# Whole 128x128 products for a 5x1 grouped convolution, with the result brought to its layout by transfers

## The chip, the core and the metric

One core of a Trainium2 chip runs the whole program. The metric is the device time of one execution in microseconds (us). The engines are TensorE (PE, with its weight loads as PEld), VectorE (DVE), ScalarE (ACT), GpSimd (POOL) and SyncE (SP); SP, ACT and POOL can issue DMA transfers.

## The reference, cut to what matters

Input x is 16 images of 128 channels, 32x32, f32. Two residual blocks follow one another; the change lies in the first.

```python
x = x + L0(_gn(x), p1, p3, p4, p5, p6)     # the change is in here
x = x + L1(_gn(x), conv_w, gamma, beta)

def L0(x, p1, p3, p4, p5, p6):
    t1 = einsum('nchw,he->ncew', x, p1)                      # 32 rows -> e = 16 rows
    t3 = conv(t1, p3, 9x9, groups = c)                       # depthwise
    t4 = conv(t3, p4, 5x1, groups = c // 4)                  # 4 channels in, 4 out
    t5 = einsum('ncew,ewf->ncf', t4, p5[:, :, 0, :])
    t6 = conv(t5, p6, 1x3, groups = c)
    out = einsum('ncf,nfp->ncp', t6, rows_shifted(x))        # f = 3 * 128
```

The group normalisation `_gn` of the first block is not applied to x: everything up to t5 is linear, so the kernel runs it on x itself and on a 17th image of ones, and corrects with the mean and the factor of each group later.

## The kernel before

All 16 images stay in SBUF (`x_sb`). The stages are these.

- **t1** (L683 to L688, L504 to L518, L365): DVE transposes each image into `xa`, two buffers in turn; PE makes t1 of it (`t1_product`, 2 products of 512 columns, the first of the 17 for the image of ones); ACT copies it to `t1_all`. The transpose of image n waits for `t1_mm` n.
- **The loop of eight steps r** (32 x 4 channel groups, one of four channels in each of four 32-partition blocks b per step). On PE `convolve(r)` (L520) is followed by `mix_product(r-1)` (L538). `convolve` is the 9x9 convolution: 80 products on 32x32 tiles with 272 or 238 columns into the 4 banks `ps_t3`. ACT copies them to `t3_sb` (L396), after which `convolve(r+1)` may start. `mix_product` is the 5x1 convolution: 4 b x 4 co x 4 jl = 64 products of 128 rows x 32 output columns with 68 moving columns each. Cut so small, they put d (that is t4) into `ps_d` straight in the layout that t5 wants, output column jl in partition block jl. ACT rounds d to its high part (`d_high`, L384, two casts a step), DVE takes the low part (`d_low`, L690, four subtractions a step), both reading `ps_d` and writing `d_split`. `mix_product(r)` waits for `d_low(r-1)` by halves. An f32 product is two records in the trace.
- **SP** in step r (L258): wait for `convolve(r-2)`, issue taps r; wait for `mix_product(r-2)`, issue mix r. At r = 3 it also issues p5 (768 KB) and w. So taps r+1 goes out directly behind mix r.
- **After the loop**: PE computes the group averages (L566) ahead of `mix_product(7)`; DVE turns them into `gst`, POOL takes a power (L311), DVE makes `rs1` and a6 (L724 to L728), ACT makes g1 of image 0 (L425). PE runs `keep_clock(WARM)`: 12 filler products of 384 columns whose result nobody reads (L588), then `t5_product(0)` to `(2)`, which wait for the last `d_low`. ACT's `middle_of_u(0)` (L412) takes t5(0), DVE completes u, PE transposes it (L614), and `out_product(0)` begins the loop over the 16 images, on which the second block follows at two images' distance.
- **w forms**: `w_det` on ACT at r = 6 (L403), six small operations on POOL (L295), `w_hi` on ACT behind `d_high(7)` (L410), `w_lo` on POOL (L344).

Of the kernel before, what the change touches and what calls it, by code (L numbers as in the profile page):

```python
# [22 lines left out]
F32R = mybir.dt.float32r  # L23
# [15 lines left out]
R, B = 8, 4  # L39
JC, JL = 4, 4  # L40
# [5 lines left out]
WARM, WARM_LAST = 12, 3  # L46
# [8 lines left out]
P5_RAW_AT, P5_AT, W_DET_AT = 3, 5, 6  # L55


def build(nc, x, p1_blk_in, taps_in, mix_in, p5_in, p6, w_in, gamma, beta, out):
    ctx = ExitStack()
    with ctx:  # L60
# [46 lines left out]
        def at_quads(first, used):  # L107

            cursor[0] = region_t + used
            assert cursor[0] <= region_t + first * one_quad  # L110

        def free_behind(last):
            assert cursor[0] <= region_t + last * one_quad

        cursor[0] = region_t
        p5_raw = put("p5_raw", [JC, NF])
        w_raw = put("w_raw", [4, C])
        free_behind(2)
        w_det = put("w_det", [4, C])
        free_behind(3)  # L120
        p5_hi = put("p5_hi", [JC, NF], F32R)
        p5_lo = put("p5_lo", [JC, NF], F32R)
        free_behind(5)
        w_f = put("w_f", [5, C])
        free_behind(6)
        w_hi = put("w_hi", [5, C], F32R)
        w_lo = put("w_lo", [5, C], F32R)
        free_behind(7)
        t6_hi = put("t6_hi", [3, C], F32R)
        t6_lo = put("t6_lo", [3, C], F32R)  # L130
        u_sb = put("u_sb", [2, NF])
        q6 = put("q6", [NF])
        zp = put("zp", [J, ZP])
        assert cursor[0] <= end_t
# [3 lines left out]
        free_behind(2)  # L138
# [7 lines left out]
        z3 = put("z3", [2, J, J])  # L146
        assert cursor[0] <= end_d
# [3 lines left out]
        ones_row = put("ones_row", [HALF])  # L151
# [29 lines left out]
                 "w_det w_f w_hi w_lo conv t3_ev d_mm d_hi d_lo p5_hi p5_lo u_part "  # L181
# [5 lines left out]
        taps_sem = [sem(f"s_taps_in{k}") for k in range(2)]  # L187
        mix_sem = [sem(f"s_mix_in{k}") for k in range(2)]
# [33 lines left out]
        def d_views(r, some):  # L222

            def pick(part):
                v = d_split[:, :, part, :, :].rearrange("p n j (b g c) -> p b g c j n", b=B, g=R)
                return v[:, some, r]
            form = "p b (c j n) -> p b c j n" if isinstance(some, slice) else "p (c j n) -> p c j n"
            src = ps_d[:, some, 0:J * NO].rearrange(form, c=CI, j=JC)
            return src, pick(0), pick(1)

# [130 lines left out]
        def _(act):  # L361
# [3 lines left out]
            def t1_copy(i):  # L365
                ps = ps_t1[i % 4].rearrange("p (j g) -> p j g", g=G)
                act.wait_ge(s["t1_mm"], i + 1)
                act.copy(t1[:, :, 2:2 + J, (i - 1) % NO].rearrange("p g j -> p j g"), ps).then_inc(s["t1_hi"], 1)  # L368
# [14 lines left out]

            def d_high(r):  # L384
                for h in range(2):
                    act.wait_ge(s["d_mm"], 2 * r + h + 1)
                    if r == 0 and h == 0:
                        act.wait_ge(s["act_stats"], 2 * BY_ACT)
                    src, hi, _ = d_views(r, slice(2 * h, 2 * h + 2))
                    act.copy(hi, src).then_inc(s["d_hi"], 1)  # L390

            for r in range(R):
                act.wait_ge(s["conv"], r + 1)
                if r >= 2:
                    act.wait_ge(s["d_mm"], 2 * (r - 1))
# [7 lines left out]
                if r == W_DET_AT:  # L403
                    act.wait_ge(s["w_raw"], 16)
                    act.copy(w_f[:, 0, :], w_raw[:, 0, :])
                    act.mul(w_det[:, 0:3, :], w_raw[:, 1:4, :], 1.0 / 32)
                    act.mul(w_det[:, 3, :], w_raw[:, 1, :], -1.0 / 32).then_inc(s["w_det"], 1)
            d_high(R - 1)
            act.wait_ge(s["w_f"], 1)
            act.copy(w_hi[:, :, :], w_f[:, :, :]).then_inc(s["w_hi"], 1)  # L410
# [10 lines left out]
            def g1_full(n):  # L421

                if n >= 1:
                    act.wait_ge(s["t5"], n + 2)
# [51 lines left out]
            g1_full(0)  # L476
            middle_of_u(0)
# [25 lines left out]
        def _(pe):  # L503
            def t1_product(i):  # L504
# [5 lines left out]
                for v in range(2):  # L510
                    rhs = xa[:, (i - 1) % 2, v:W:2, :] if i >= 1 else ones_row[:, :]
                    mm = pe.matmul(ps_t1[i % 4], p1_blk[:, v, :], rhs, start=(v == 0), stop=(v == 1))  # L512
# [25 lines left out]
            def mix_product(r):  # L538
# [3 lines left out]
                if r == 0:  # L542
                    pe.wait_ge(s["t1_hi"], NO)
                n = JC * NO
                for h in range(2):
                    if r >= 1:
# [128 lines left out]
        def _(dve):  # L675
# [20 lines left out]
            halves = [(n, hh) for n in range(BY_ACT, N) for hh in range(2)]  # L696
            for n, hh in halves[:EARLY]:
                x_statistics(n, hh)
            for r in range(R):
# [14 lines left out]
                if r >= 1:  # L714
                    d_low(r - 1)
# [5 lines left out]
            d_low(R - 1)  # L721
# [203 lines left out]
```

## Time and profile before

| | us |
|---|---|
| median of 3 runs | 325.52 (322.61 to 326.25) |
| the profiled execution, whole | 325.89 |
| its span in the trace | 324.2 |
| t1 stage | 0 to 45.3 |
| the loop of eight steps | 45.3 to 115.9 |
| fillers to the start of `out_product(0)` | 115.9 to 133.0 |
| the 16 images, both blocks | 133.0 to 293 |
| last sums, normalisation, stores | 293 to 324.2 |

A timeline row reads: start us, duration us, engine, line, operation, output<-inputs, shape, count of instructions, and in brackets the engine's idle time before it with what ended it.

### The profile page before, as it was taken

Reading aid. Unit: us, or ns where it says so; the run is one execution under the profiler, and the core shown is the slowest. Engines: PE = TensorE matmul, PEld = TensorE weight load, DVE = VectorE, ACT = ScalarE, POOL = GpSimd, SP = SyncE. Lnnn points to the kernel's source line nnn. Section 1 sums busy time; section 2 is a strip of 40 time slices with the busy share of each in tenths; the row PEclk is TensorE's granted clock in tenths of the full one; section 3 lists DMA queues with packets and bytes.
Section 4 is the critical chain, followed back from the end, with each engine's and each line's share of the span. In section 5 each row is a group of like instructions: output and inputs, shape, how many; then the busy total and the mean of one; then the engine's idle time right before and its main releaser. Section 6 shows DMA issues by size and latency. Waiting matters only on the chain.

```text
span 324.2 us, 7775 instructions
## 1 busy us (share of the span) xinstructions
PE 259.3 (80%) x3272; PEld 197.6 (61%) x3272; DVE 239.7 (74%) x478; ACT 197.4 (61%) x262; POOL 139.2 (43%) x136
## 2 busy tenths in 40 slices
PE   1999987777676699989999999999999998871000
PEld 1333344546444568778999888999888997750000
DVE  2599992553446382777899999999999999765992
ACT  1477842442455453266487877787877778455990
POOL 4000000000004350057888888888888988541000
PEclk9999999997999999999999999999999999987555
DMA  7992001252122000000000000000000000000699
GB/s 288 412 409 88 0 2 44 78 206 73 39 77 77 6 4 0 0 2 0 1 2 0 1 2 1 0 3 0 0 2 0 2 1 1 0 2 0 274 404 357
DMA packets 7858, 23.17 MB, mean 71 GB/s; under 512 B 1168, under 2 KB 1296, under 8 KB 7824
## 3 DMA queue, kind: packets, MB, share of 16 engines
q1 hardware_dynamic: 6672, 18.49, 15.3%
q10 hardware_dynamic: 1152, 4.19, 3.3%
q8 instruction: 26, 0.43, 0.5%
q14 instruction: 8, 0.07, 0.1%
HBM read 14.29 MB, written 8.39 MB: 70 GB/s over the span
## 4 chain that ended last, share of the span: by engine, by line
PE 68%; DVE 12%; issue 7%; ACT 4%; POOL 4%; DMA 2%; DVEq 0%; POOLq 0%; SPq 0%
PE low L532 10%; PE low L214 8%; PE low L216 8%; PE low L215 8%; PE high L512 7%; PE high L552 5%; DVE x_sb L871 5%; DVE xa L687 4%; PE high L634 4%; PE high L214 4%; PE high L216 3%; PE high L215 3%; PE low L588 3%; PE high L638 2%; DMA p_blk<-in_p_blk 2%
## 5 line engine op out<-in xcount | busy, mean ns | idle before, releaser
L694 DVE TENSOR_TENSOR d_split<-high,d_split 128x272 fp32r<-128x272 f32 x32 | 23.6, 795 | 35.6 <-ACT d_split L390 35.5
L316 POOL TENSOR_TENSOR g_lo<-y_sb,g_hi 128x1024 fp32r<-128x1024 f32 x15 | 35.9, 2392 | 18.6 <-ACT g_hi L432 18.6
L307 POOL TENSOR_TENSOR p_lo<-p_raw,p_hi 128x384 fp32r<-128x384 f32 x4 | 3.9, 1001 | 92.4 <-ACT p_hi L402 92.4
L340 POOL TENSOR_TENSOR g_lo<-y_sb,g_hi 128x1024 fp32r<-128x1024 f32 x15 | 36.1, 2408 | 14.4 <-ACT y_sb L472 14.4
L532 PE MATMUL low<-t_all,taps 32*32 32x272 f32 (+1 forms) x1280 | 32.0, 387 | 9.6 <-issue 7.1
L687 DVE STREAM_TRANSPOSE xa<-x_sb 128x1024 f32<-128x1024 f32 x16 | 30.6, 1954 | 11.5 <-DMA x_sb<-in_x 5.8
L214 PE MATMUL low<-g_hi,t_hi 128*128 128x512 f32 x96 | 37.6, 392 | 0.7 <-DVE t_lo L791 0.7
L216 PE MATMUL low<-g_hi,t_lo 128*128 128x512 f32 x96 | 37.5, 391 | 0.0
L215 PE MATMUL low<-g_lo,t_hi 128*128 128x512 f32 x96 | 37.4, 390 | 0.0
L512 PE MATMUL high<-xa,p_blk 128*128 128x512 f32 x64 | 31.9, 638 | 2.1 <-DVE xa L687 2.1
L471 ACT ACTIVATE g_hi<-x_sb,rs 128x1024 fp32r<-128x1024 f32 x16 | 21.3, 1333 | 19.5 <-POOL rs L325 19.5
L532 PEld LDWEIGHTS low<-t_all,taps 32*32 32x32 f32 x1280 | 19.3, 103 | 20.5 <-issue 13.1
L552 PE MATMUL high<-t_sb,mix 128*32 128x68 f32 x1024 | 20.2, 233 | 10.5 <-issue 8.8
L390 ACT CAST d_split<-high 128x544 fp32r<-128x544 f32 x16 | 19.2, 1237 | 13.4 <-PE high L552 13.2
L552 PEld LDWEIGHTS high<-t_sb,mix 128*32 128x32 f32 x1024 | 17.5, 116 | 14.6 <-issue 14.3
L396 ACT COPY t_sb<-low 128x1088 f32<-128x1088 f32 x8 | 8.5, 1068 | 28.9 <-PE low L532 28.9
L368 ACT COPY t_all<-high 128x512 f32<-128x512 f32 x17 | 18.4, 1099 | 12.5 <-PE high L512 12.5
L764 DVE TENSOR_TENSOR x_sb<-x_sb,low 128x512 f32<-128x512 f32 x32 | 21.6, 676 | 5.7 <-PE low L216 5.5
L512 PEld LDWEIGHTS high<-xa,p_blk 128*128 128x128 f32 x64 | 11.6, 199 | 22.8 <-DVE xa L687 12.8
L214 PE MATMUL high<-p_hi,d_split 128*128 128x384 f32 x68 | 24.6, 361 | 0.0
L216 PE MATMUL high<-p_hi,d_split 128*128 128x384 f32 x68 | 23.0, 339 | 0.0
L215 PE MATMUL high<-p_lo,d_split 128*128 128x384 f32 x68 | 23.0, 339 | 0.0
(117 smaller groups left out, 665.6 us busy)
## 6 DMA issues: line engine op xcount, KB each, us to landing
out<-x_sb SPq DMA_DIRECT2D x6, 1024.0 KB, 4.9
x_sb<-in_x ACTq DMA_DIRECT2D x8, 512.0 KB, 12.0
x_sb<-in_x SPq DMA_DIRECT2D x8, 512.0 KB, 12.5
taps<-in_taps SPq DMA_DIRECT2D x8, 320.0 KB, 4.7
mix<-in_mix SPq DMA_DIRECT2D x8, 256.0 KB, 2.9
out<-x_sb SPq DMA_DIRECT2D x3, 512.0 KB, 2.8
p_raw<-in_p SPq DMA_DIRECT2D x1, 768.0 KB, 4.9
out<-x_sb SPq DMA_DIRECT2D x2, 256.0 KB, 2.0
```

Of the source, the lines that this page charges most:

```text
L214: nc.tensor.matmul(ps, w[0], m[0], start=start, stop=False)
L215: nc.tensor.matmul(ps, w[0], m[1], start=False, stop=False)
L216: return nc.tensor.matmul(ps, w[1], m[0], start=False, stop=stop)
L316: pool.tensor_tensor(g1_lo[:, W:W + HW], y_sb[:, n, :], g1_hi[:, W:W + HW].bitcast(F32), ALU.subtract).then_inc(s["g1_lo"], 1)
L340: pool.tensor_tensor(g2_lo[:, :], y_sb[:, n, :], g2_hi[:, :].bitcast(F32), ALU.subtract).then_inc(s["g2_lo"], 1)
L471: act.activation(rows_of(g2_hi[:, :]), pixels, ACT.Identity, **norm).then_inc(s["g2_hi"], 1)
L512: mm = pe.matmul(ps_t1[i % 4], p1_blk[:, v, :], rhs, start=(v == 0), stop=(v == 1))
L532: mm = pe.matmul(ps_t3[32 * ci:32 * ci + 32, b, j0 * NO:j1 * NO], taps[q, r % 2, w:w + 2 * E], t1_all[q, row + j0:row + j1, :].rearrange(" ...
L552: mm = pe.matmul(ps_d[32 * jl:32 * jl + 32, b, n * co:n * co + n], mix[:, r % 2, w:w + 2 * E], t3_sb[:, r % 2, b, n * jl:n * jl + n], star ...
L687: dve.transpose(xa[:, n % 2], x_sb[:, n, :].rearrange("p (h w) -> p w h", w=W)).then_inc(s["xa"], 1)
L694: dve.tensor_tensor(lo, src, hi.bitcast(F32), ALU.subtract).then_inc(s["d_lo"], 1)
L764: dve.tensor_tensor(x_sb[:, n, sl], x_sb[:, n, sl], ps_o[:, sl], ALU.add).then_inc(s["x1"], 1)
```

## The change

For steps 0 to 5 (`RS = 6`) `mix_product` becomes four products of 128x128 with 272 columns. Their result has output channel co in the partition blocks instead of jl. ACT copies it from PSUM to SBUF (`t4_copy` to `t4_sb`), and 16 SBUF-to-SBUF transfers a step (`shuffle`: 32 partitions, 1,088 bytes each, 35 KB a transfer) carry block (co, jl) to block (jl, co) of `d_st`: 8 are issued by SP, 8 by POOL. `d_high` and `d_low` read `d_st` and run two steps late. Steps 6 and 7 stay as before. `t4_sb` lies over images 13 to 15 of `x_sb`, so DVE takes their statistics first, and SP loads them again after the loop. The loads of p5 and w move to r = 5. `w_det` moves on ACT from r = 6 to behind `d_high(7)`, and `w_hi` behind `g1_full(0)`; POOL's p5_lo and `w_forms` follow its transfers. The image of ones is computed with 32 columns and broadcast. WARM is 5 in place of 12.

```diff
-WARM, WARM_LAST = 12, 3
+WARM, WARM_LAST = 5, 3
+RS = 6
+RESIDENT = 13
...
+        def mixed(r, h):
+            return r + 1 if r < RS else RS + 2 * (r - RS) + h + 1
+        blocks = [(jl, co) for jl in range(JL) for co in range(CI)]
+        def shuffle(eng, r, some, done):
+            eng.wait_ge(s["t4_ev"], r + 1)
+            if r >= 2:
+                eng.wait_ge(s["d_lo"], B * (r - 1))
+            for jl, co in some:
+                eng.dma_start(d_st[32 * jl:32 * jl + 32, r % 2, co].rearrange("p b k -> p (b k)"),
+                              t4_sb[32 * co:32 * co + 32, r % 2, jl].rearrange("p b k -> p (b k)")
+                              ).then_inc(done[r % 2], 16)
+        def shuffled(eng, r):
+            for done in (d_in, d_in_pool):
+                eng.wait_ge(done[r % 2], 16 * 8 * (r // 2 + 1))
...                                                # SP, step r
-                sp.wait_ge(s["d_mm"], 2 * (r - 1))
+                sp.wait_ge(s["d_mm"], r - 1)
                 load_mix(r)
-                if r == P5_RAW_AT:
+                shuffle(sp, r - 2, blocks[:8], d_in)
+                if r == 5:
                     sp.dma_start(p5_raw[:, :, :], p5_in).then_inc(s["p5_raw"], 16)
                     sp.dma_start(w_raw[:, :, :], w_in).then_inc(s["w_raw"], 16)
+            for r in (RS - 2, RS - 1):
+                shuffled(sp, r)
+            for n in range(RESIDENT, N):
+                load_x(sp, n)
...                                                # POOL
+            for r in range(RS):
+                shuffle(pool, r, blocks[8:], d_in_pool)
             for jc in range(JC):
                 pool.wait_ge(s["p5_hi"], jc + 1)
...                                                # ACT
+            def t4_copy(r):
+                act.wait_ge(s["d_mm"], mixed(r, 0))
+                if r == 0:
+                    act.wait_ge(s["x_used"], 2 * (N - RESIDENT))
+                act.copy(t4_sb[:, r % 2, :, :, :],
+                         ps_d[:, :, 0:J * NO].rearrange("p b (l k) -> p l b k", l=JL)).then_inc(s["t4_ev"], 1)
             def d_high(r):
+                if r < RS:
+                    shuffled(act, r)
...
-                if r >= 1:
-                    d_high(r - 1)
+                if 1 <= r <= RS:
+                    t4_copy(r - 1)
...
-                if r == W_DET_AT:
-                    ...
+                if r >= 2:
+                    d_high(r - 2)
+            for r in (R - 2, R - 1):
+                d_high(r)
+            act.wait_ge(s["w_raw"], 16)
+            act.copy(w_f[:, 0, :], w_raw[:, 0, :])
+            act.mul(w_det[:, 0:3, :], w_raw[:, 1:4, :], 1.0 / 32)
+            act.mul(w_det[:, 3, :], w_raw[:, 1, :], -1.0 / 32).then_inc(s["w_det"], 1)
...
             g1_full(0)
+            act.wait_ge(s["w_f"], 1)
+            act.copy(w_hi[:, :, :], w_f[:, :, :]).then_inc(s["w_hi"], 1)
             middle_of_u(0)
...                                                # PE, mix_product
+                elif r <= RS:
+                    pe.wait_ge(s["t4_ev"], r)
+                if r < RS:
+                    for b in range(B):
+                        mm = pe.matmul(ps_d[:, b, 0:J * NO], mix[:, r % 2, C * b:C * b + C], t3_sb[:, r % 2, b, :],
+                                       start=True, stop=True)
+                    mm.then_inc(s["d_mm"], 1)
+                    return
...                                                # DVE, and the loop's last steps
-                if r >= 1:
-                    d_low(r - 1)
+                if r >= 2:
+                    d_low(r - 2)
...
-            d_low(R - 1)
+            for r in (R - 2, R - 1):
+                d_low(r)
```

## Rows read from the trace of the kernel before

**Rows 1.** The page's busy times: us, share of the span, instructions

```profile
PE 259.3 (80%) x3272; PEld 197.6 (61%) x3272; DVE 239.7 (74%) x478; ACT 197.4 (61%) x262; POOL 139.2 (43%) x136
```

**Rows 2.** The chain that ended last, one step of the loop: start, us, what

```profile
95.08 1.93 PE low L532 x70
97.01 1.00 issue
...
100.04 0.84 PE high L552 x46
100.88 0.97 issue
...
103.34 1.25 PE low L532 x44
```

**Rows 3.** Groups of instructions by form, 44 to 132 us: busy, mean ns, idle before

```profile
L694 DVE TENSOR_TENSOR d_split<-high,d_split 128x272 fp32r<-128x272 f32 x32 | 23.6, 795 | 35.6 <-ACT d_split L390 35.5
...
L390 ACT CAST d_split<-high 128x544 fp32r<-128x544 f32 x16 | 19.2, 1237 | 13.4 <-PE high L552 13.2
...
L396 ACT COPY t_sb<-low 128x1088 f32<-128x1088 f32 x8 | 8.5, 1068 | 28.9 <-PE low L532 28.9
```

**Rows 4.** The timeline of SP's queue: start and length of each issue

```profile
1.72 3.01 SPq L234 DMA_DIRECT2D x_sb<-in_x  x6
...
58.54 0.33 SPq L242 DMA_DIRECT2D mix<-in_mix  x1
...
66.87 0.60 SPq L264 DMA_DIRECT2D p_raw<-in_p  x1
...
67.99 0.43 SPq L239 DMA_DIRECT2D taps<-in_taps  x1
```

**Rows 5.** The tile taps: from issue to landing

```profile
DMA to landing us min/median/max: 2.9/4.7/19.8
```

**Rows 6.** The chain that ended last, around the load of p5

```profile
71.43 3.48 issue
74.91 3.17 PE high L552 x110
```

**Rows 7.** Busy times in one stretch of it, with the granted clock (PEclk)

```profile
75.00:76.00 1.00, 1.00 (x40) 1.00 (x44) 0.00 (x0) 0.00 (x0) 0.00 (x0) 0.50 0.00 0
```

**Rows 8.** The timeline of the first products and transposes

```profile
6.67 3.75 PE L512 MATMUL high<-ones_row,p_blk 128*128 128x512 f32 x4 [6.67 <-DMA p_blk<-in_p_blk]
...
13.52 3.80 DVE L687 STREAM_TRANSPOSE xa<-x_sb 128x1024 f32<-128x1024 f32 x2 [4.03 <-PE high L512]
```

**Rows 9.** The timeline of the w forms and from the last casts to out_product(0)

```profile
104.50 0.49 ACT L405 COPY w_f<-w_raw 128x128 f32<-128x128 f32 x1
...
105.69 0.46 POOL L298 TENSOR_TENSOR w_f<-w_det 128x128 f32<-128x128 f32 x1 [5.17 <-ACT w_det L407]
...
108.00 0.45 POOL L303 TENSOR_TENSOR w_f<-w_det,w_f 128x128 f32<-128x128 f32 x1
...
114.71 2.90 ACT L390 CAST d_split<-high 128x544 fp32r<-128x544 f32 x2 [1.69 <-PE high L552]
...
115.52 2.93 POOL L311 TENSOR_TENSOR rs<-rs,minus_half 128x16 f32<-128x16 f32 x1 [7.06 <-DVE rs L720]
115.85 8.01 PE L588 MATMUL low<-x_sb,g_mean 128*128 128x384 f32 x24
...
117.32 0.83 ACT L410 CAST w_hi<-w_f 128x640 fp32r<-128x640 f32 x1
...
118.97 1.03 DVE L724 SCALAR_TENSOR_TENSOR rs<-gs,rs 128x16 f32<-128x16 f32 x1
...
120.78 1.24 ACT L425 ACTIVATE g_first<-x_sb,rs 128x1024 f32<-128x1024 f32 x1 [2.63 <-DVE a L728]
...
126.01 0.58 ACT L419 ACTIVATE q<-high,p_sb 128x384 f32<-128x384 f32 x1 [4.00 <-PE high L216]
...
132.99 0.50 PE L214 MATMUL low<-g_hi,t_hi 128*128 128x512 f32 x1
```

More of the change, by code:

```diff
@@ L115, in build @@
         cursor[0] = region_t
+        d_st = put("d_st", [2, CI, B, JC * NO])
+        free_behind(2)
+        at_p5 = cursor[0]
         p5_raw = put("p5_raw", [JC, NF])
+        at_w = cursor[0]
         w_raw = put("w_raw", [4, C])
-        free_behind(2)
+        free_behind(4)
         w_det = put("w_det", [4, C])
-        free_behind(3)
+        free_behind(5)
         p5_hi = put("p5_hi", [JC, NF], F32R)
+        free_behind(6)
         p5_lo = put("p5_lo", [JC, NF], F32R)
-        free_behind(5)
+        free_behind(7)
         w_f = put("w_f", [5, C])
-        free_behind(6)
+        t6_hi = put("t6_hi", [3, C], F32R)
+        t6_lo = put("t6_lo", [3, C], F32R)
+        zp = put("zp", [J, ZP])
+        assert cursor[0] <= end_t
+        cursor[0] = at_p5
         w_hi = put("w_hi", [5, C], F32R)
         w_lo = put("w_lo", [5, C], F32R)
-        free_behind(7)
-        t6_hi = put("t6_hi", [3, C], F32R)
-        t6_lo = put("t6_lo", [3, C], F32R)
+        assert cursor[0] <= at_w
+        cursor[0] = at_w
         u_sb = put("u_sb", [2, NF])
-        q6 = put("q6", [NF])
-        zp = put("zp", [J, ZP])
-        assert cursor[0] <= end_t
         cursor[0] = region_t
@@ L137, in build @@
         g1_lo = put("g1_lo", [(H + 2) * W], F32R)
-        free_behind(2)
+        assert cursor[0] <= at_p5
+        cursor[0] = region_t - (N - RESIDENT) * HW * 4
+        t4_sb = put("t4_sb", [2, JL, B, JC * NO])
+        assert cursor[0] <= region_t
         cursor[0] = end_t
@@ L146, in build @@
         z3 = put("z3", [2, J, J])
+        q6 = put("q6", [NF])
         assert cursor[0] <= end_d
@@ L150, in build @@
         p1_blk = put("p1_blk", [2, C])
-        ones_row = put("ones_row", [HALF])
+        ones_row = put("ones_row", [G])
         x_junk = put("x_junk", [HW])
@@ L180, in build @@
         names = ("const ones pads w_raw p5_raw p6_in p1_in xa x_used act_stats t1_mm t1_hi "
-                 "w_det w_f w_hi w_lo conv t3_ev d_mm d_hi d_lo p5_hi p5_lo u_part "
+                 "w_det w_f w_hi w_lo conv t3_ev d_mm t4_ev d_hi d_lo p5_hi p5_lo u_part "
                  "st1 gst_mm gst gst_q rs1 t5 u_act u t6_mm t6_hi t6_lo g1_f g1_hi g1_lo o_half o_mm x1 "
@@ L187, in build @@
         taps_sem = [sem(f"s_taps_in{k}") for k in range(2)]
+        d_in = [sem(f"s_d_in{k}") for k in range(2)]
+        d_in_pool = [sem(f"s_d_in_pool{k}") for k in range(2)]
         mix_sem = [sem(f"s_mix_in{k}") for k in range(2)]
@@ L226, in pick @@
                 return v[:, some, r]
-            form = "p b (c j n) -> p b c j n" if isinstance(some, slice) else "p (c j n) -> p c j n"
-            src = ps_d[:, some, 0:J * NO].rearrange(form, c=CI, j=JC)
-            return src, pick(0), pick(1)
+            pair = isinstance(some, slice)
+            if r < RS:
+                form = "p c b (j n) -> p b c j n" if pair else "p c (j n) -> p c j n"
+                src = d_st[:, r % 2, :, some, :].rearrange(form, j=JC)
+            else:
+                form = "p b (c j n) -> p b c j n" if pair else "p (c j n) -> p c j n"
+                src = ps_d[:, some, 0:J * NO].rearrange(form, c=CI, j=JC)
+            return src, pick(0), pick(1)
+        def mixed(r, h):
[12 more added lines that the diff above has]
+                eng.wait_ge(done[r % 2], 16 * 8 * (r // 2 + 1))
         block = ctx.enter_context(nc.Block())
@@ L365, in t1_copy @@
             def t1_copy(i):
-                ps = ps_t1[i % 4].rearrange("p (j g) -> p j g", g=G)
+                ps = ps_t1[i % 4]
+                ps = ps.rearrange("p (j g) -> p j g", g=G) if i else ps[:, 0:G].unsqueeze(1).broadcast_to([128, J, G])
                 act.wait_ge(s["t1_mm"], i + 1)
@@ L382, in _ @@
                     x_moments(ACT_STATS[i])
+            def t4_copy(r):
[4 more added lines that the diff above has]
+                         ps_d[:, :, 0:J * NO].rearrange("p b (l k) -> p l b k", l=JL)).then_inc(s["t4_ev"], 1)
             def d_high(r):
+                if r < RS:
+                    shuffled(act, r)
+                if r == 0:
+                    act.wait_ge(s["act_stats"], 2 * BY_ACT)
                 for h in range(2):
-                    act.wait_ge(s["d_mm"], 2 * r + h + 1)
-                    if r == 0 and h == 0:
-                        act.wait_ge(s["act_stats"], 2 * BY_ACT)
+                    if r >= RS:
+                        act.wait_ge(s["d_mm"], mixed(r, h))
                     src, hi, _ = d_views(r, slice(2 * h, 2 * h + 2))
@@ L402, in _ @@
                         act.copy(p5_hi[:, jc, :], p5_raw[:, jc, :]).then_inc(s["p5_hi"], 1)
-                if r == W_DET_AT:
[L404 to L410, printed above, removed]
+                if r >= 2:
[6 more added lines that the diff above has]
+            act.mul(w_det[:, 3, :], w_raw[:, 1, :], -1.0 / 32).then_inc(s["w_det"], 1)
             def middle_of_u(k):
@@ L421, in g1_full @@
             def g1_full(n):
+                if n >= RESIDENT:
+                    act.wait_ge(x_in[n], 2 * 16)
                 if n >= 1:
@@ L510, in t1_product @@
                 for v in range(2):
-                    rhs = xa[:, (i - 1) % 2, v:W:2, :] if i >= 1 else ones_row[:, :]
-                    mm = pe.matmul(ps_t1[i % 4], p1_blk[:, v, :], rhs, start=(v == 0), stop=(v == 1))
+                    rhs, ps = (xa[:, (i - 1) % 2, v:W:2, :], ps_t1[i % 4]) if i else (ones_row[:, :], ps_t1[0][:, 0:G])
+                    mm = pe.matmul(ps, p1_blk[:, v, :], rhs, start=(v == 0), stop=(v == 1))
                 mm.then_inc(s["t1_mm"], 1)
@@ L694, in d_low @@
                     dve.tensor_tensor(lo, src, hi.bitcast(F32), ALU.subtract).then_inc(s["d_lo"], 1)
-            halves = [(n, hh) for n in range(BY_ACT, N) for hh in range(2)]
+            halves = [(n, hh) for n in (*range(RESIDENT, N), *range(BY_ACT, RESIDENT)) for hh in range(2)]
             for n, hh in halves[:EARLY]:
```

10 lines of the change are left out of this document (4 added, 6 removed).

## The prediction, made before the changed kernel was run

> **What bounds the kernel now.** I read the page's busy times first: PE is busy for 259.3 of 324.2 us [rows 1], so a gain has to come out of PE's time or of a wait in front of it. The change lies ahead of 133 us, so I read the chain that ended last in the loop of eight steps. A plain step runs from the start of one convolution at 95.08 to the next at 103.34, 8.26 us [rows 2]. In it the convolution takes 100.04 - 95.08 - 1.00 = 3.96 us, the 5x1 mix 103.34 - 100.04 - 0.97 = 2.33 us, and 1.97 us are "issue", in which PE waits for nothing the profile shows. The two pauses fall inside runs of small products whatever stage these belong to; a step has 160 + 128 = 288 records. I read them as a cost per instruction, about 1.97 / 288 = 6.8 ns a record. ACT and DVE have room in this loop: a step asks ACT for one copy (1.07) and two casts (1.24 each), DVE for four subtractions (0.80 each) [rows 3]. The loop is bound by PE and its supply.
>
> Behind the loop the reader is to see two chains side by side [rows 9]: PE with 12 fillers to 123.86 and t5(0) to 126.01, and POOL's power, DVE's factors and ACT's g1, ready at 122.02. PE's is the later one, by 4 us.
>
> **The mix in steps 0 to 5.** A filler is the nearest row to a full-size f32 product: 24 records of 384 columns in 8.01 us [rows 9], 0.87 ns a column. The new mix is 8 records of 272: 1.9 us against 2.33. The issue pauses go from 288 records to 168: 1.2 us against 1.97. By PE alone a step becomes 3.96 + 1.9 + 1.2 = 7.1 us. If the pauses vanish it is 5.9; if each becomes as long as the one beside p5's load (3.48 us, [rows 6]) it is above before. The new transfers make the second more likely than the first.
>
> **What SP's queue does to it.** Taps m+3 used to go out right behind mix m+2, which waits for the end of `mix_product(m)`. Now 8 transfers stand between them, and these wait for `t4_copy(m)`. From the end of `mix_product(m)`: copy with hand-offs 1.3 us (1.07 in [rows 3]); 8 issues; then taps land at the earliest 2.9 us after issue [rows 5]. For an issue the rows give 0.33 (alone) and 0.50 (3.01 / 6, back to back) [rows 4]; these transfers are small, so I take 0.40, 3.2 us. With 0.3 for queueing behind them taps m+3 land at 1.3 + 3.2 + 3.2 = 7.7 us. `convolve(m+3)` wants them 7.1 us after that same point, so it starts at 7.7 and two steps take 14.8: 7.4 a step. With 0.33 and no queueing there is no stall (7.1); with 0.50 it is 7.8. I take 7.5, a little more for pauses beside transfers. SP's own work is well below a step, so this is latency in a loop and not a full queue.
>
> **The loop until the end of mix(5).** Before: 58.54 to 103.34, 44.8 us for five steps, one of them lengthened by the 3.48 us pause during p5's load [rows 2, 4, 6]. After: 5 x 7.5 = 37.5, plus p5 and w, which now go ahead of taps 6: 1.1 us of issue (66.87 to 67.99, [rows 4]) and about 1.4 for their bytes, 40.0 in all. Gain 4.8. The first mix gives 0.5 more.
>
> **The image of ones.** Its four records run from 6.67 to 10.4 at half the speed of later ones, and DVE waits 4.03 us, until 13.52, for the product behind them [rows 8]. With 32 columns they need some 1.4 us, so 2.1 us of this go. If PE's records reach their full speed no earlier than before (13 us), the next product runs partly slow; I keep 1.6 (0.5 to 2.2). The transposes pace the rest of the stage and shift as they are. So mix(5) ends at 103.3 - 1.6 - 0.5 - 4.8 = 96.4 us, 6.9 earlier.
>
> **From there to the last cast.** Before, d_high(7) ended at 117.6 [rows 9], 14.3 behind mix(5). Now d_high(5) waits for the transfers of step 5, and everything else queues behind it on ACT: 1.3 us for the copy, 8 issues on POOL, 2.2 to land. No row shows a transfer issued by POOL. The nearest rows give the bounds of one issue: 0.33, SP's alone [rows 4], and, lacking any better, the 1.07 that an engine takes to touch as many bytes per partition four times over, the copy of 128x1088 [rows 3]. I take the middle, 0.7: 1.3 + 5.6 + 2.2 = 9.1, at 105.5. Then, counted from that: d_high(5) 2.5, first half of d_high(6) 3.7; DVE meanwhile d_low(5) from 1.3 to 4.5, d_low(6) to 6.1 and 7.7; `mix_product(7)` in its old form, halves at 6.2 and 8.0; the casts of d_high(7) end at 11.2. PE has been idle for over 6 us ahead of `mix_product(7)`. After the 3.48 us pause of [rows 6] the granted clock was 0.50, the lower level of 1.2 GHz [rows 7], and 110 records took 3.17 us (28.8 ns each), so a half of the mix takes 1.8; that is in the sum. d_high(7) ends at 105.5 + 11.2 = 116.7: of 6.9 us only 0.9 are left, since the pipeline of transfers and two late steps drains here.
>
> The Trainium skill (DMA: Bandwidth & Descriptors, section Specifications) gives about 1 us to the first byte for a transfer from GpSimd against 0.6 us from SP. No row here shows the former; as a price of each issue, which is my estimate from that page, it would put the last cast 2.4 us later.
>
> **The tail.** Here the change adds a serial chain [rows 9]. From the end of d_high(7): w_det on ACT 1.2 (104.50 to 105.69), w_forms on POOL 2.8 (to 108.45), and only behind them POOL's power 3.0, which before ran at 115.52, while the casts still ran; DVE's factors 1.8 (118.97 to 120.78), g1 of image 0 1.2, w_hi 0.8; with hand-offs 11.0 us until `middle_of_u(0)`. Before it was 126.01 - 117.61 = 8.4. From there to `out_product(0)` 132.99 - 126.01 = 7.0. So 18.0 in place of 15.4: 2.6 lost. The seven fillers taken out (4.7 us of PE) let t5(0) end some 4 us earlier relative to d_low(7), but nobody waits for it any more: ACT comes later. PE does t5(0) to (2) (3 x 2.1), two fillers, and is then idle for 3 to 6 us until the transposes. By [rows 6, 7] that costs clock: the fillers and the first of `out_product(0)` at half rate. I take 1.2 us (0 to 2.5).
>
> **Sum.** `out_product(0)` at 116.7 + 18.0 + 1.2 = 135.9 against 133.0: 2.9 later. Behind it nothing changes; the reload of images 13 to 15 (1.5 MB) lies long ahead of its use. Profiled execution 325.9 + 2.9 = 328.8; it stood 0.4 above the median, so 328.4.
>
> **Rivals.**
> - *PE's saving arrives (faster).* Pauses shrink with the instruction count, an issue costs 0.33 on either queue, and taps land in time: steps of 6.7 us, mix(5) at 103.3 - 2.1 - (44.8 - 33.5 - 2.0) = 91.9, transfers landed after 6.5 (ACT's own work is the limit then), last cast at 109.6, `out_product(0)` at 128.8: -4.2, about 321. For it: PE is the bound in [rows 1, 2]. Against it: every term has to be at its lower end. It decides once the last cast ends before 113.8, which is 3.8 us (tail 2.6, clock 1.2) ahead of before.
> - *POOL's issues bound the loop (slower).* From 0.9 us an issue, 8 of them are a step of 7.2 to 8 us; at 1.07, six steps are 51 us behind the first copy at about 57, so the last lands near 111 and `out_product(0)` follows 30.4 later, near 141: +8, about 334. This is also where the page's 1 us leads.
> - *A wash.* The loop gains a few us more than I say (steps of 7.1, p5 hidden), the tail takes them: 325 to 326.
> - That the change does not do what it says: the 64 small products are plainly gone from six steps; no chance to speak of.
>
> **How the numbers follow.** My forecast's own case (steps 7.3 to 7.7, POOL 0.6 to 0.8) 0.38, with 326.5 to 330.5; the wash 0.17; faster 0.25; POOL-bound 0.20. A measurement here tells about 1% from no change, 3.3 us: the limits are 322.3 and 328.8. Of my own case somewhat under half lies above 328.8. Faster 0.26; same 0.35; slower 0.39. Range 320.5 to 333.5.
>
> **What would show it.** Right: convolutions in the chain waiting for the transfer of taps by some 0.5 us a step; the last cast within 2 us of 117; POOL's power only behind w_forms; ACT's u(0) released by w_hi and not by PE; a stretch of 3 us or more without PE ahead of the transposes, at lower granted clock behind it. Wrong: steps under 7 us or over 8; issues on POOL far from 0.7; u(0) still released by PE.

## The result

The changed kernel takes 332.0 us (median of 4 runs, 330.09 to 333.36) against 325.48 before: a ratio of 1.021, 95% interval 1.013 to 1.029. On a second chip it was 331.25 against 324.65, 1.021 (1.012 to 1.030). It is 2% slower; the forecast was 328.4, slower being the likeliest of three, with a range of 320.5 to 333.5.

Its profiled execution took 330.09 us, 4.2 more than the one before (325.89), with a span of 328.3. The busy times, to be read beside [rows 1]:

```profile
PE 255.2 (78%) x2538; PEld 195.4 (60%) x2538; DVE 238.4 (73%) x478; ACT 202.6 (62%) x268; POOL 164.4 (50%) x184
```

PE does 4 us less work and 734 records fewer (720 of the mix, 14 of the seven fillers), and the kernel is longer. So PE waits more. Where is seen in PE's own timeline (start, duration, engine, line, and in brackets the idle time in front with what ended it). L587 is the convolution, L603 the new mix:

```profile
54.21 2.10 PE L603 MATMUL high<-t_sb,mix 128*128 128x272 f32 x8
56.24 3.41 PE L587 MATMUL low<-t_all,taps 32*32 32x272 f32 x160
59.58 2.10 PE L603 MATMUL high<-t_sb,mix 128*128 128x272 f32 x8
66.45 4.81 PE L587 MATMUL low<-t_all,taps 32*32 32x272 f32 x160 [4.77 <-DMA taps<-in_taps]
71.19 2.10 PE L603 MATMUL high<-t_sb,mix 128*128 128x272 f32 x8
...
83.27 4.76 PE L587 MATMUL low<-t_all,taps 32*32 32x272 f32 x160 [3.75 <-DMA taps<-in_taps]
...
93.98 4.81 PE L587 MATMUL low<-t_all,taps 32*32 32x272 f32 x160 [3.91 <-DMA taps<-in_taps]
98.71 2.10 PE L603 MATMUL high<-t_sb,mix 128*128 128x272 f32 x8
```

A step in which PE waits for nothing is now 3.4 + 2.0 = 5.4 us (56.24 to 61.6). Three times in six steps PE waits for taps, 12.4 us in all, and each time the convolution behind the wait takes 4.8 us in place of 3.4. The longer convolution is the clock's doing. In stretches of the changed kernel (columns: stretch, length, busy times of PE, PEld, DVE, ACT, POOL, granted clock, DMA share, GB/s), the convolution after a wait stands beside one without:

```profile
66.50:71.00 4.50, 4.50 (x160) 3.53 (x160) 3.69 (x6) 0.16 (x1) 0.48 (x1) 0.62 0.40 119
73.30:77.00 3.70, 3.46 (x157) 2.30 (x160) 1.52 (x2) 3.47 (x3) 2.31 (x5) 1.00 0.51 123
```

PE had been idle for 4.8 us, and the granted clock of the first row, 0.62, is a mean of its two levels: most of this convolution ran at the lower one (1.2 GHz), its end at 2.4 GHz again.

SP's queue says why taps are late. These rows answer [rows 4]:

```profile
56.34 0.33 SPq L275 DMA_DIRECT2D mix<-in_mix  x1
57.44 5.56 SPq L256 DMA_DIRECT2D d_st<-t_sb  x8
63.04 0.58 SPq L272 DMA_DIRECT2D taps<-in_taps  x1
```

And the chain that ended last, at the same place, runs through it: PE's mix, ACT's copy, eight issues, the landing of taps, PE's convolution.

```profile
56.35 1.07 ACT t_sb L429
57.44 0.60 SPq L256
...
62.41 0.59 SPq L256
...
63.04 3.37 DMA taps<-in_taps
66.41 0.04 issue
```

mix(5) ends at 100.8 (103.3 before). Of these 2.5 us, 1.6 are the image of ones (first convolution at 43.72 in place of 45.33); the five steps from mix(0) to mix(5) take 44.5 us where they took 44.8. So the loop gains next to nothing from the whole products, and behind it more is lost. From mix(5) to the last cast it now takes 21.6 us (14.3 before): this drain costs 7.3. From the last cast to `out_product(0)` it takes 15.2 (15.4 before): a serial chain more and seven fillers fewer, nearly even. The tail, as in [rows 9], L441 being the casts, L459 w_f, L336 and L341 the first and last of the w forms, L351 the power, L531 w_hi, L470 `middle_of_u(0)`, L222 `out_product(0)`:

```profile
109.13 2.23 ACT L441 CAST d_split<-d_st 128x544 fp32r<-128x544 f32 x2 [2.19 <-DMA d_st<-t_sb]
...
121.33 1.07 ACT L441 CAST d_split<-high 128x544 fp32r<-128x544 f32 x1 [2.05 <-PE high L615]
122.21 0.30 ACT L459 COPY w_f<-w_raw 128x128 f32<-128x128 f32 x1
...
123.20 0.46 POOL L336 TENSOR_TENSOR w_f<-w_det 128x128 f32<-128x128 f32 x1 [11.14 <-ACT w_det L461]
...
125.92 2.95 POOL L351 TENSOR_TENSOR rs<-rs,minus_half 128x16 f32<-128x16 f32 x1
...
131.01 0.71 ACT L531 CAST w_hi<-w_f 128x640 fp32r<-128x640 f32 x1
131.62 0.57 ACT L470 ACTIVATE q<-high,p_sb 128x384 f32<-128x384 f32 x1
...
137.59 0.50 PE L222 MATMUL low<-g_hi,t_hi 128*128 128x512 f32 x1
```

`out_product(0)` starts at 137.6, 4.6 us later than before (132.99): 7.3 - 2.5 - 0.2. From there to the end both kernels take about the same, 190.7 and 191.2 us: the difference lies ahead of it.

A second profile of the changed kernel, of the runs on the second chip (330.69 us), shows the same picture with other numbers: five waits for taps, 15.3 us in all, mix(5) at 99.9, the last cast until 121.3, `out_product(0)` at 137.4.

### The profile page after: what moved, and what is told of

It is laid out like the page before. It is cut to its first block, busy times and chain, and to the rows that moved or that the text cites. A ratio compares the mean times of both kernels' runs of the same rounds, so it can differ in the third digit from the quotient of the medians.

```text
span 328.3 us, 6431 instructions
## 1 busy us (share of the span) xinstructions
PE 255.2 (78%) x2538; PEld 195.4 (60%) x2538; DVE 238.4 (73%) x478; ACT 202.6 (62%) x268; POOL 164.4 (50%) x184
## 4 chain that ended last, share of the span: by engine, by line
PE 55%; DVE 14%; SPq 7%; ACT 6%; POOL 6%; DMA 5%; issue 5%; DVEq 0%; POOLq 0%
PE low L222 8%; PE low L224 8%; PE low L223 8%; PE high L567 6%; SPq L256 6%; PE low L587 5%; DVE x_sb L935 5%; DVE xa L750 4%; PE high L697 4%; PE high L222 3%; PE high L224 3%; PE high L223 3%; DMA taps<-in_taps 3%; PE high L701 2%; PE high L603 2%
## 5 line engine op out<-in xcount | busy, mean ns | idle before, releaser
L256 POOL DMA_DIRECT2D d_st<-t_sb x48 | 23.7, 501 | 78.8 <-ACT t_sb L429 78.6
L757 DVE TENSOR_TENSOR d_split<-d_st,d_split 128x272 fp32r<-128x272 f32 x24 | 18.7, 844 | 39.2 <-ACT d_split L441 39.2
L587 PE MATMUL low<-t_all,taps 32*32 32x272 f32 (+1 forms) x1280 | 33.2, 446 | 16.5 <-DMA taps<-in_taps 12.4
L587 PEld LDWEIGHTS low<-t_all,taps 32*32 32x32 f32 x1280 | 22.9, 111 | 26.7 <-DMA taps<-in_taps 14.1
L222 PE MATMUL low<-g_hi,t_hi 128*128 128x512 f32 x96 | 37.6, 391 | 0.7 <-DVE t_lo L855 0.7
L567 PE MATMUL high<-xa,p_blk 128*128 128x512 f32 x64 | 33.4, 655 | 1.5 <-DVE xa L750 1.5
L567 PEld LDWEIGHTS high<-xa,p_blk 128*128 128x128 f32 x64 | 11.8, 203 | 22.2 <-DVE xa L750 12.7
L447 ACT COPY t_sb<-low 128x1088 f32<-128x1088 f32 x8 | 8.7, 1088 | 25.7 <-PE low L587 25.7
L222 PE MATMUL high<-p_hi,d_split 128*128 128x384 f32 x68 | 24.5, 361 | 0.0
L874 DVE SCALAR_TENSOR_TENSOR y_sb<-zh,y_sb 128x512 f32<-128x512 f32 x32 | 21.3, 703 | 0.1
L222 PEld LDWEIGHTS low<-g_hi,t_hi 128*128 128x128 f32 x96 | 18.0, 188 | 5.2 <-DVE t_lo L855 1.3
L867 DVE TENSOR_TENSOR y_sb<-low,zh 128x512 f32<-128x512 f32 x32 | 20.4, 678 | 0.9 <-POOL zh L375 0.9
```

Source lines behind the costliest of these rows:

```text
L222: nc.tensor.matmul(ps, w[0], m[0], start=start, stop=False)
L256: eng.dma_start(d_st[32 * jl:32 * jl + 32, r % 2, co].rearrange("p b k -> p (b k)"), t4_sb[32 * co:32 * co + 32, r % 2, jl].rearrange("p b ...
L567: mm = pe.matmul(ps, p1_blk[:, v, :], rhs, start=(v == 0), stop=(v == 1))
L587: mm = pe.matmul(ps_t3[32 * ci:32 * ci + 32, b, j0 * NO:j1 * NO], taps[q, r % 2, w:w + 2 * E], t1_all[q, row + j0:row + j1, :].rearrange(" ...
L874: dve.scalar_tensor_tensor(yr[:, a], zh[:, n % 2, 1:J + 1, :], 3.0, yr[:, a], ALU.mult, ALU.add, accum_out=y_sums[:, n, a:a + 1]).then_inc ...
```

## The experiments

Ratios are to the kernel before, in alternating runs on the same chip, with 95% intervals. Places in a trace are those of one execution: with the same loop, mix(5) ended at 99.2, 99.9, 100.8 and 101.7 in four profiles, so a shift of 1 or 2 us in the loop means nothing by itself. The theory: (1) eight issues in front of taps delay the convolution; (2) the transfers and the two-step delay of d lengthen the drain behind mix(5); (3) the w forms moved in front of the power lengthen the tail; the whole products by themselves do save PE time. The main rivals: the products save nothing, or the costs overlap so that undoing one shows little.

**1. Taps ahead of the transfers.**

```diff
+            sp.wait_ge(s["conv"], 1)
+            load_taps(2)
             for r in range(2, R):
-                sp.wait_ge(s["conv"], r - 1)
-                load_taps(r)
                 sp.wait_ge(s["d_mm"], r - 1)
                 load_mix(r)
+                if r + 1 < R:
+                    sp.wait_ge(s["conv"], r)
+                    load_taps(r + 1)
                 shuffle(sp, r - 2, blocks[:8], d_in)
```

> The changed kernel with one edit: SP issues taps r+1 right behind mix r, ahead of its 8 transfers of the step, not behind them. Theory (taps late): in the changed kernel PE waits 12.4 us for taps in the profiled execution, since eight issues of 0.63 us stand in front of them; with the edit this wait goes to under 2 us, the steps shrink to about 7.0 us, mix(5) ends near 92 us in place of 100.8, and the kernel takes about 8 us less, 322 to 325, about 0.99 of the kernel before. Rival A (transfers themselves are the limit: ACT's wait for d_st or longer issue pauses take the place of the wait for taps): less than 3 us of gain, 327 to 330, with the wait for d_st by ACT grown from 5.5 us. Rival B (the tail is what costs): mix(5) ends earlier but out_product(0) moves by less than half of that.

Measured: 322.03 us, 0.999 (0.996 to 1.002), against 1.021 of the changed kernel: 2.2%, some 7 us. mix(5) ends at 90.5, `out_product(0)` starts at 128.9. So late taps were the larger of the two costs undone one at a time (here and in experiment 2). I had expected under 2 us of waiting for taps to be left; it is 4.2, in one wait, where the 1 MB of p5 and w goes ahead of taps:

```profile
83.87 4.64 PE L590 MATMUL low<-t_all,taps 32*32 32x272 f32 x160 [2.81 <-ACT t_sb L450]
88.44 2.10 PE L606 MATMUL high<-t_sb,mix 128*128 128x272 f32 x8
94.73 5.64 PE L590 MATMUL low<-t_all,taps 32*32 32x272 f32 x160 [4.19 <-DMA taps<-in_taps]
```

Rival A is partly true. ACT now waits 15.4 us for d_st in the whole loop (5.5 in the changed kernel), and three convolutions wait for its copy, 6.0 us in all (1.3 of it in step 1, as in every kernel here): once taps are in time, the transfers are the next to be late. A mixed verdict on the mechanism, then; on the size the theory was nearly right (7 us of the 8, and 0.999 where I had about 0.99).

**2. The w forms back to their place**, w_det on ACT ahead of d_high(5), w_hi directly behind d_high(7).

```diff
+                if r == R - 1:
+                    (w_f, w_det: the three ACT operations)
                 if r >= 2:
                     d_high(r - 2)
...
             for r in (R - 2, R - 1):
                 d_high(r)
-            (w_f, w_det)
+            act.wait_ge(s["w_f"], 1)
+            act.copy(w_hi[:, :, :], w_f[:, :, :]).then_inc(s["w_hi"], 1)
```

> The changed kernel with one edit: w_det goes on ACT in front of d_high(5), once the last convolution has freed its place, and w_hi directly behind d_high(7), as before the change. So POOL's six small operations no longer stand between the last cast and POOL's power. Theory (serial chain in the tail): the power runs while the last casts do, rs1 is there at about 124.8 in place of 129.8, u(0) is then bound by PE's t5(0), which the five fillers at the lower clock hold back to 128.2; out_product(0) starts 3.4 us earlier (134.2), the kernel takes about 327. Rival (the chain is only one of two, and PE's idle time and clock shift with it): under 1 us.

Measured: 326.48 us, 1.016 (1.010 to 1.021), 0.5% under the changed kernel. The point estimate is half of what I expected, and the intervals overlap, so by time alone this is not settled. The trace shows the mechanism: ACT waits 2.4 us for the factors in place of 6.7, u(0) is released by PE's t5(0) again (at 126.1), and `out_product(0)` starts at 133.1 in place of 137.6. Part of that 4.5 comes from a loop that happened to end 1.6 us earlier.

**3. No transfers.** d_high and d_low read `t4_sb`, so this kernel leaves out bringing d to its layout, and its output is not the right one. Two waits are added to keep `t4_sb` whole: the copy of step r waits for d_low(r-2), and the reload for d_low(5). Nothing else is left out.

> The changed kernel without its 96 transfers: d_high and d_low read ACT's copy t4_sb directly, so d is in the wrong layout and the numbers are wrong; every other instruction stays, with taps directly behind mix. It shows what the four whole products and the copy give by themselves. Theory (the transfers and what queues behind them cost it all): no wait for taps, steps of 7.0 us, mix(5) ends near 91.5, d_high(5) waits for nothing but ACT's own work, the last cast ends near 109 in place of 122.4, the kernel takes 316 to 319, 0.975 of before. Rival (whole products give nothing, issue pauses only move): steps stay near 8 us, last cast no earlier than 116, 325 or more.

Measured: 316.24 us, 0.982 (0.979 to 0.985). Its chain shows two steps of 5.4 us, the second ending at 66.2:

```profile
55.51 3.34 PE low L590 x143
58.85 2.03 PE high L606 x8
60.88 3.34 PE low L590 x142
64.21 2.03 PE high L606 x8
```

mix(5) ends at 85.8, 15 us earlier than in the changed kernel and 17.5 earlier than before. I had expected 91.5; the steps are shorter than forecast, with fewer pauses. Yet the last cast ends at 107.7, 21.9 us behind mix(5) (14.3 before). The rest of the gain goes there, without any transfer: both d_high(4) and d_high(5) are still to be done when the loop ends, and mix(7) waits for d_low(6) behind them:

```profile
98.60 2.90 PE L618 MATMUL high<-t_sb,mix 128*32 128x68 f32 x90 [5.25 <-DVE d_split L760]
105.16 1.35 PE L618 MATMUL high<-t_sb,mix 128*32 128x68 f32 x38 [3.66 <-issue]
```

The second row's pause began at 101.5, while the reload of images 13 to 15 (1.5 MB, issued from 96.5) was running out. In the kernel before, a pause of the same length began during the load of p5 [rows 6]. With this pause the drain is as long as with the transfers (21.6); without its 3.7 us it would be 18.2, still 3.9 more than before. So a good part of the drain is the two-step delay and what queues on ACT and DVE behind it, not the transfers.

**4. The image of ones alone**, put into the kernel before.

> The kernel before with one part of the change: the image of ones with 32 columns, its t1 broadcast by ACT's copy. Theory: the first convolution starts at 43.7 in place of 45.3, everything behind it moves with it, 1.6 us less (0.995 of before). Rival (later waits swallow it): no difference.

Measured: 321.13 us, 0.996 (0.993 to 1.000). The first convolution starts at 43.71, exactly as in the changed kernel (43.72). 1.1 us by time; consistent with 1.6.

**5. Both orders mended, reload late**: experiments 1 and 2 together, and `sp.wait_ge(s["t5"], 1)` ahead of the reload.

> The changed kernel with the edits of e1_taps_first and e2_w_early together, and the reload of images 13 to 15 held back until t5(0). In e1 the wait of ACT for the power still ran behind the last cast (u(0) 10.6 us after it). Theory (the two costs lie one behind the other on one path, so they add): e1 gave 2.2% and e2 0.6% against the changed kernel on their chip; together 2.8% or a little more, about 0.993 of the kernel before. The late reload takes its 1.5 MB from beside mix(7): in e3 a pause of 3.66 us lay there; in e1 only 1.2, so it adds 0 to 1 us here. Rival (the gains overlap, since with an earlier rs1 the fillers and t5 bind): 0.998.

Measured: 318.87 us, 0.987 (0.981 to 0.994), where I had about 0.993. The gains add (2.2% and 0.5%), and a little more, within the noise. What the late reload gives by itself was not measured: experiment 1, with the early reload, has no pause inside mix(7) either.

**6. Step 6 ahead of step 5 in the drain.**

```diff
-                if r >= 2:
+                if 2 <= r < R - 1:
                     d_high(r - 2)
-            for r in (R - 2, R - 1):
+            for r in (R - 2, R - 3, R - 1):
                 d_high(r)            # and d_low(r) on DVE, the counts waited for in the same order
```

> e9_three with one more edit: behind the loop ACT and DVE take the halves of step 6, which come from PSUM and need no transfer, ahead of those of step 5, whose transfers land last. So mix(7) no longer waits for the transfers. Theory (the two-step delay of d makes the drain: from the end of mix(5) to the last cast it took 21.6 us in the changed kernel, 14.3 before): mix(7) starts about 4 to 5 us earlier, PE's idle time in front of it shrinks, and the kernel is 3 to 5 us faster than e9_three, 0.980 to 0.985 of before. Rival (d_high(5) and its transfers then end last in its place): under 1.5 us.

Measured: 316.26 us, 0.980 (0.973 to 0.987), 0.7% or 2.6 us under experiment 5, with overlapping intervals; I had expected 3 to 5. The profile is of the slowest of the four executions (318.69), so it has to be read with care. From mix(5) to the last cast it has 22.9 us, 3.1 less than the profile of experiment 5; but its mix(5) ended 1.8 later, so the last cast moved by 1.4 only, from 113.6 to 112.3. ACT still has d_high(4) in front, which was held until 96.85 by its transfers behind p5's bytes. And the five fillers behind mix(7) took 5.6 us in place of 3.8, so that t5(0) was no earlier.

**7. 6 transfers on SP, 10 on POOL.**

> e7_drain_swapped with the 16 transfers of a step split 6 on SP and 10 on POOL in place of 8 and 8. In the changed kernel an issue took 0.63 us on SP and 0.50 on POOL, so SP's half ended 1.7 us after POOL's. Theory (SP's issues are the later half): d_st lands 1.2 us earlier in each step, ACT's waits for it shrink, up to 2 us in all. Rival (landing is set by the transfers' own time beside taps, mix and p5): no difference.

Measured: 315.96 us, 0.978 (0.972 to 0.985). ACT's waits for d_st did shrink, from 13.3 to 8.8 us in the loop and drain; by time it is not to be told from experiment 6.

**8. The parts that need no new layout**, in the kernel before: the image of ones, and WARM 5.

> The kernel before with the two parts of the change that need no new layout: the image of ones with 32 columns and five fillers in place of 12. In the trace of before t5(0) waits for the fillers until 123.9, while the last d_low ends at 119.1 and ACT has g1 at 122.0. Theory: t5(0) moves from 123.4 to 119.3, u(0) from 126.0 to 122.1, all behind it by about 4 us, minus what a lower clock costs if PE then idles; with the 1.6 us of the ones image 4 to 5.5 us faster, 0.983 to 0.988 of before. Rival (the fillers keep the clock, and their time comes back as half-rate products): 0.995, as e4_before_ones alone.

Measured: 317.87 us, 0.985 (0.979 to 0.992). With experiment 4's 0.4% for the ones, the fillers give 1.1%, 3.6 us. The trace agrees: from the end of mix(7) to `out_product(0)` it takes 12.7 us in place of 17.1. In the kernel before, t5(0) did wait for fillers. u(0) moves from 126.0 to 118.2 (I had 122.1; mix(7) itself ended 3.7 us earlier in this profile, of which the ones explain 1.6), right behind g1 of image 0:

```profile
117.06 1.24 ACT L426 ACTIVATE g_first<-x_sb,rs 128x1024 f32<-128x1024 f32 x1 [2.66 <-DVE a L729]
118.21 0.56 ACT L420 ACTIVATE q<-high,p_sb 128x384 f32<-128x384 f32 x1
```

**9. The same fillers in the changed kernel**: `WARM = 12`.

> The changed kernel with 12 fillers again in place of 5. In its trace u(0) starts at 131.62, released by w_hi, while t5(0) was done at 128.2. Theory (nobody waited for the fillers any more): 7 fillers more put t5(0) some 4.7 us later, to 132.9, so only about 1.3 us reach the end: 0.4% slower than the changed kernel, while in the kernel before the same seven were worth about 1.1%. Rival (the fillers do bind): 1.4% slower.

Measured: 330.82 us, 1.017 (1.009 to 1.024), against 331.25, 1.021 (1.012 to 1.030), of the changed kernel in the same series. No difference by time, but the 1.3 us I expected would not show at this noise. In the traces u(0) starts at 132.1 with 12 fillers, and at 131.6 and 130.5 in the two profiles with 5; `out_product(0)` starts at 139.1, against 137.6 and 137.4. With 12 the chain that ended last is PE's alone from mix(7) on (fillers, t5(0) to (2), transposes). So the seven fillers are worth about 1.5 us here at most, where the kernel before lost 4.4 by them.

> The changed kernel itself, beside the others on the same chip: about 1.02 of before, as its first runs (1.013 to 1.029).

**10. p5 out of the loop**: experiment 7 with p5 issued behind the last transfer, rounded on ACT ahead of d_high(7), its low part on POOL behind the power, and w_hi on ACT behind the high part of g1 of image 0.

> e8_drain_6_10 with the 768 KB of p5 moved out of the loop: SP issues it behind the last transfers, ACT rounds it between d_high(5) and d_high(7), POOL takes its low part behind the power (and w_hi goes behind g1 of image 0). In e8 the stretch of the p5 load still shows: a wait of 2.2 us for taps, d_high(4) held until 96.3, and DVE's subtractions from d_st at 1.55 us each beside POOL's p5_lo in place of 0.75. Theory (p5's bytes in front of taps 6, and POOL's work beside DVE's, cost the loop's end 3 to 4 us): 2 to 4 us faster than e8, 0.967 to 0.972 of before. Rival (p5_lo, now late, holds t5(0) back): no gain, 0.978 or worse.

Measured: 316.18 us, 0.972 (0.965 to 0.979). The point is 0.6% under experiment 7's, measured on another chip with overlapping intervals; of the 2 to 4 us expected, about 2 are in it, not clear of noise. No wait for taps over 0.3 us is left. The rival, that p5's low part holds t5(0), is not borne out: POOL ends it at 111.7, while PE is in its five fillers until 113.5 (4.6 us at a granted clock of 0.76), and t5(0) follows them without a wait. ACT waits 1.9 us for t5(0), so by PE's fillers. A new cost lies behind: with w_hi so late, POOL's w_lo runs beside DVE's low part of g1, which takes 2.57 us in place of 1.22 and holds `out_product(0)` by 0.8. By its ratio this is the fastest of the kernels tried, 2.8% under the kernel before, of which 1.5% need no whole products at all (experiment 8).

## Why the prediction was right, and where it was not

**The direction was right, the place only in part.** "Slower" had 0.39, hardly more than "same" with 0.35, so the direction alone proves little. The forecast put `out_product(0)` 2.9 us later; it was 4.6. But it had the last cast 0.9 us earlier than before, and the tail with its clock 3.8 longer. Measured, the last cast ended 4.8 us later and the tail took 0.2 less. The loss lies ahead of the last cast, where I had a small gain, and not in the tail, where I had all of it. Stage by stage against the forecast: mix(5) 4.4 us too late, the drain 1.3 longer, the tail with its clock 4.0 shorter. That these nearly cancel is luck.

Each of the three mechanisms named (taps behind eight issues, drain of two late steps, serial chain in the tail) is in the trace, and undoing the first moved the time beyond the intervals (experiment 1), as did the third together with the late reload (0.987 against 0.999). For the drain alone the time moved less than the intervals, and the trace has to speak (experiments 3 and 6).

**The signs.** Of those I named as right, POOL's power behind w_forms and u(0) released by w_hi are there, and waits for taps too, but of 2.5 us a step and not 0.5. The last cast was 5.4 us behind 117, not within 2. A stretch of 3 us without PE and the lower clock behind it are in the second profile only. Two of those I named as wrong are there: steps of 8.9 us, and POOL's issues at 0.50.

**The image of ones:** 1.6 us forecast, the first convolution at 43.72 against 45.33. Right. (The four records with 32 columns took 1.03 us in experiment 4; no row gave the 1.4 of the sum.)

**PE's own step was too long.** I put the pauses at 6.8 ns a record and a step at 7.1 us. With whole products it is 5.4 where no pause falls in it. Pauses are no fixed price per record: in experiment 3 two steps run without one. But they are not gone either: in experiment 10, where PE hardly waits for taps, the six steps behind mix(0) have six of them, 4.5 us in all. The convolution itself takes 3.34 and not 3.96 us. That part of [rows 2] held more than PE's work, which I read as if it were work.

**SP's issue was too cheap.** This is the term that failed. I took 0.40 us, between 0.33 and 0.50. Eight took 5.2 to 5.9 us: 0.59 each with 0.04 between, and now and then one of 1.1 to 1.4. Taps 3 landed 10.1 us behind the end of mix(0), where the sum had 7.7; the difference is 5.56 - 3.2 = 2.4, all of it the issues. By my own formula with the right sizes, a step should have been (10.1 + 3.4 + 2.0) / 2 = 7.75; it was 44.5 / 5 = 8.9.

**The clock in the loop was missing.** Of the 5.7 us that five steps took beyond that formula, 4.2 are the clock, 1.4 in each of three convolutions. The rest goes to p5, whose taps landed 5.4 us after issue in place of 3.4. I had not thought of the clock here, though [rows 6, 7] showed it for a wait shorter than these.

**And one error hid another.** In the formula two steps are the way of taps plus one step of PE. That PE's step was put 1.7 too long therefore made two steps 1.7 too long, against 2.4 too short by the issues. From the 40.0 forecast for the five steps to the 44.5 measured: issues +6.0, PE's step -4.3, clock +4.2, and -1.4 for what I had added for p5 and pauses. mix(5) would have been forecast 4.3 us earlier still, had I got PE's step right alone.

**POOL's issue was too dear.** I took 0.7, the middle of 0.33 and 1.07. It is 0.50:

```profile
L256 POOL DMA_DIRECT2D d_st<-t_sb x48 | 23.7, 501 | 78.8 <-ACT t_sb L429 78.6
```

So the rival of a loop bound by POOL was wrong in its price. The later half was SP's, at 109.13, 8.3 us behind mix(5), where I had 9.1. The page of the Trainium skill (DMA: Bandwidth & Descriptors, Specifications), from which I had estimated 1 us an issue, is about the first byte; the trace gives half of that for an issue and shows POOL's as the cheaper of the two. The Trainium skill calls, on the same page (section "Issuing engines are not separate DMA queues"), the sequencer's time for an issue "usually small relative to the DMA itself". For eight 35 KB transfers this case shows the contrary: 5.2 to 5.9 us of issues, while the last of them in step 5 landed 1.85 us after its issue began, and 320 KB of taps landed in 3.4.

**The drain:** 11.2 us forecast from the landing to the last cast, 13.3 measured (109.1 to 122.4). d_low(5) took 3.68 in place of 3.2, DVE's four small operations on the group averages (0.7 us) ran ahead of d_low(6), and mix(7) had a pause of 0.92 in it beside the low clock that was in the sum. The structure of the sum was right here: from mix(5) to the last cast it had 20.3 us, and it took 21.6.

**The tail:** 18.0 us forecast from the last cast to `out_product(0)`, 15.2 measured, and 15.4 before. The chain I named is there link by link, but shorter: w_det 0.8 in place of 1.2, DVE's factors 0.96 in place of 1.8 (in the trace of before they were running beside POOL's w_lo), and u to `out_product(0)` 6.0 in place of 7.0, since t5(1) was done already. That nobody waits for the five fillers is in the rows of the tail: t5(0) is done at 128.2, u(0) starts at 131.62 behind w_hi.

**The clock of the tail:** forecast 1.2 us behind an idle PE. It came in one of the two profiles of the changed kernel. In the first, the five fillers ran mostly at the lower level, 5.3 us, PE was idle for 1.7 us only, and `out_product(0)` started at 2.4 GHz. In the second, the fillers took 4.1, PE was idle for 3.0, and the transposes, the next fillers and the first product ran at the lower level. From u(0) to `out_product(0)` it took 6.9 us in place of 6.0:

```profile
134.78 0.81 PE L677 MATMUL high<-ident,u_sb 128*128 128x128 f32 x3 [3.00 <-DVE u_sb L820]
135.38 2.77 PE L651 MATMUL low<-x_sb,g_mean 128*128 128x384 f32 x4
137.38 1.15 PE L222 MATMUL low<-g_hi,t_hi 128*128 128x512 f32 x1
```

The same is in experiment 1, where PE was idle for 3.9 us and `out_product(0)` started at 128.87, its first product taking 1.20 us in place of 0.50. The stretch just ahead of it, transposes and fillers, at half rate:

```profile
126.00:129.00 3.00, 2.81 (x8) 1.91 (x8) 2.59 (x6) 1.87 (x3) 0.00 (x0) 0.50 0.00 0
```

So the sum came near for partly wrong reasons: mix(5) was 4.4 us later than forecast, and drain, tail and clock together 2.7 shorter.

## What to carry to other kernels

A queue that carries both bulk loads and small transfers should issue the load that the bounding engine needs next in front of them: here that order was worth 2.2%. The whole-size products themselves, with all orders mended, gave less (0.978 with them, 0.985 without, experiments 7 and 8, a difference within the noise). Small transfers are to be priced by their issue, here about 0.5 us each on POOL and 0.6 on SP for 35 KB, no less than the issue of a load of 320 or 768 KB (0.33 to 0.59 as a rule), and 16 a step need to be counted like instructions of an engine. Before believing a sum that came near, compare it stage by stage: this one had its loss in the wrong stage. And when an operation is moved behind the loop "where there is room", look at what queues behind it on each engine: a filler, or a stage two steps late, costs nothing or everything according to which chain ends last.

## What the hardware showed that I had not expected

- The issue of a 32-partition SBUF-to-SBUF transfer of 35 KB took 0.50 us on POOL and 0.59 or more on SP.
- Pauses of PE between small products are not proportional to the number of records. With 128 small mix records they were 0.5 to 1.2 us each (once 1.75), about two in a step; they were absent from two steps of experiment 3 with 8 large ones in their place, but there again in experiment 10 (0.25 to 1.25 us). Long ones (2.4 to 3.7 us) began while p5 was being loaded, in the kernel before and in experiments 4 and 8, and while the reload ran in experiment 3, and outlasted the load by about 2 us. A load beside PE does not suffice, though: in experiments 1 and 5 to 7 no pause beside p5's load was over 0.7 us (1.8 in experiment 10). What causes the pauses is not shown.
- DVE's subtraction with both inputs in SBUF, beside subtractions and sums on POOL, took up to 1.55 us in place of 0.75, and POOL's own small ones beside it 0.96 in place of 0.46. From the timelines of DVE (four subtractions in the first row) and POOL in experiment 7; POOL's low part of p5 (96.50 to 100.4) ran beside the first of them:

```profile
97.53 6.22 DVE L762 TENSOR_TENSOR d_split<-d_st,d_split 128x272 fp32r<-128x272 f32 x4 [6.60 <-ACT d_split L445]
...
100.35 0.96 POOL L340 TENSOR_TENSOR w_f<-w_det 128x128 f32<-128x128 f32 x1
101.27 0.96 POOL L341 TENSOR_TENSOR w_f<-w_det 128x128 f32<-128x128 f32 x1
```

The Trainium skill (SBUF — State Buffer, section "Who interferes with whom") says that a DVE instruction with two SBUF inputs contends with a GpSimd instruction that reads SBUF. The traces agree: in the kernel before, the subtraction read PSUM and SBUF, and such a one beside POOL's low part of p5 took 0.75 us in experiment 8. Taking d from `d_st` brought this contention in; it was not in the forecast.
